# x3 transposed by VectorE blocks and a round trip through DRAM, in place of TensorE transposes

## What was changed

x3 is written to `cur` as before. VectorE then transposes it in 32x32 blocks into `hid`'s first half, one transfer puts that into a scratch tensor in DRAM, and a second brings it back with blocks crossed over the partitions, into `hid`'s second half. ScalarE takes the high part from there, GpSimd (no longer VectorE) the low part. The product Y has the same matmuls, with its left operand read as contiguous 128 columns. All turn strings, the order of some steps and the order of the loads at the start are replaced.

```diff
 STEPS_PE:  ... hT0, hT1, ... x2T, Sa, S, P1, agga, agg, x3T, Ya, Y, s_row, Ra, R      (before)
 STEPS_PE:  ... hT1, hT0, ... x2T, Sa, P1, S, agg, agga, Ya, Y, s_row, Ra, R           (after)
 STEPS_DV:  x3Tl becomes x3B;  STEPS_GP:  x3Tl added after rs3
 TURNS_SP, the repeating part:  a0 x0 o0 a1 x1 o1 a2 x2 o2 a3 x3 o3                    (before)
 TURNS_SP, the repeating part:  t0 o3 b0 a0 x0 t1 o0 b1 a1 x1 t2 o1 b2 a2 x2 t3 o2 b3 a3 x3   (after)
 TURNS_PE, the end:  2132322332 2333223232 3232333333 33333                            (before)
 TURNS_PE, the end:  1323200223 0333330101 1221213323 233                              (after)
...
+        def after_both(one, other, q, it):
+            return max(after(one, q, it), after(other, q, it), key=lambda wait: wait[1])
...
+        B = 32
+        S = P // B
+        scratch = per_lane(lambda q: nc.dram_tensor(f"blocks{q}", [P, T * F], F32).ap())
+        turned = [hid[q][:, 0:T, :].rearrange("p t f -> p (t f)") for q in range(LANES)]
+        crossed = [hid[q][:, T:2 * T, :].rearrange("p t f -> p (t f)") for q in range(LANES)]
+        x3_T = per_lane(lambda q: [v[:, :, :].rearrange("p t n -> p (t n)")
+                                   .rearrange("p (t k n) -> p t k n", t=T, k=T) for v in op[q]])
+        x3_parts = per_lane(lambda q: [v.rearrange("p t k (a b) -> p (t k) a b", a=S) for v in x3_T[q]])
+        x3_home = per_lane(lambda q: crossed[q].rearrange("p (a c b) -> p c a b", a=S, b=B))
...
+            def blocks_away(q, it):
+                sp.wait_ge(*after("x3B", q, it))
+                sp.dma_start(scratch[q][:, :], turned[q]).then_inc(blocks_out[q], 16)
+
+            def blocks_home(q, it):
+                sp.wait_ge(blocks_out[q], it.count(16, 16))
+                sp.dma_start(crossed[q].rearrange("p (a e) -> p a e", a=S),
+                             scratch[q].rearrange("(a b) (s e) -> (b s) a e", b=B, s=S)).then_inc(blocks_back[q], 16)
...
-            def x3_transpose(q, it):
-                pe.wait_ge(*after("x3", q, it))
-                cur_transpose(q)
+            def product_y(q, t, passes, start=True, stop=True):
+                for i, j in passes:
+                    for k in range(T):
+                        last = nc.tensor.matmul(
+                            ps[q][:, t, 0:F + 2], x3_T[q][i][:, t, k, :], wp[j][:, k, 0:F + 2],
+                            start=start and (i, j, k) == (*passes[0], 0),
+                            stop=stop and (i, j, k) == (*passes[-1], T - 1))
+                return last
...
             def y3_start(q, it):
                 weights_split(it, "w", "v")
                 pe.wait_ge(*after("x3Th", q, it))
-                product(banks(q)[1:], op[q], wp, T, F + 2, passes=LEFT_HIGH, stop=False).then_inc(pe_done[q], 1)
+                product_y(q, 1, LEFT_HIGH, stop=False).then_inc(pe_done[q], 1)
...
             def y3_end(q, it):
                 pe.wait_ge(*after("x3Tl", q, it))
-                product(banks(q)[1:], op[q], wp, T, F + 2, passes=LEFT_LOW, start=False)
-                product(banks(q)[:1], op[q], wp, T, F + 2).then_inc(pe_done[q], 1)
+                product_y(q, 1, LEFT_LOW, start=False)
+                product_y(q, 0, LEFT_HIGH, stop=False)
+                product_y(q, 0, LEFT_LOW, start=False).then_inc(pe_done[q], 1)
...
+            def x3_high(q, it):
+                act.wait_ge(blocks_back[q], it.count(16, 16))
+                nc.scalar.activation(x3_parts[q][0], x3_home[q], ACT.Copy).then_inc(sc_done[q], 1)
...
+            def x3_blocks(q, it):
+                dve.wait_ge(*after("x3", q, it))
+                nc.vector.transpose(turned[q].rearrange("p (s c b) -> p s c b", s=S, b=B),
+                                    cur[q][:, :, :].rearrange("p t f -> p (t f)")
+                                    .rearrange("p (c b s) -> p s c b", s=S, b=B)).then_inc(dv_done[q], 1)
...
+            def x3_low(q, it):
+                pool.wait_ge(*after("x3Th", q, it))
+                less(x3_parts[q][1], x3_home[q], x3_parts[q][0]).then_inc(gp_done[q], 1)
```

## The computation

```python
def _L2_gnn_ref(x, adj, W):
    deg = jnp.sum(adj, axis=-1, keepdims=True)
    agg = jnp.einsum('bij,bjf->bif', adj, x) / jnp.maximum(deg, EPS)
    return jax.nn.relu(jnp.einsum('bnf,of->bno', jnp.concatenate([x, agg], axis=2), W))
...
def _L3_gnn_ref(x, A_shape, w, a):
    y = x @ w
    s = y @ a
    A = s[..., :, None] + s[..., None, :]
    A = jnp.tanh(A / 8.0) * 8.0
    A = jnp.where(A >= 0, A, 0.1 * A)
    A = jnp.exp(A) * A_shape
    A = A / jnp.sum(A, axis=-1, keepdims=True)
    A = A * jnp.sum(A_shape, axis=-1, keepdims=True)
    return A @ x @ w
...
    x = _layernorm(x + _L0_gnn_ref(...), axis=-1)    # hypergraph layer, two convolutions
    x = _layernorm(x + _L1_gnn_ref(...), axis=-1)    # three GCN layers
    x = _layernorm(x + _L2_gnn_ref(x, adj, W), axis=-1)       # gives x3
    x = _layernorm(x + _L3_gnn_ref(x, adj, w, a), axis=-1)
```

## The kernel as it stood

| | before |
|---|---|
| measured, median of three | 961.45 us |
| profiled execution | 959.66 us, its span 957.9 us |
| TensorE busy | 904.5 us (94%) |
| VectorE, ScalarE, GpSimd busy | 712.7 (74%), 657.0 (69%), 497.8 us (52%) |
| chain that ended last | TensorE 81%, ScalarE 7%, GpSimd 5%, VectorE 3% |
| DMA of the main queue | 28.72 MB, 10.1% of 16 engines' span |

### One profiled run, no edit

How to read it: one execution, slowest core, us unless ns; L and a number is a source line. 1 busy time by engine, 2 the same in 40 slices (tenths; PEclk the granted TensorE clock), 3 DMA queues, 4 the chain that set the end, 5 groups by cost and what they waited for, 6 DMA issues and landing times.

```text
span 957.9 us, 18601 instructions
## 1 busy us (share of the span) xinstructions
PE 904.5 (94%) x6992; PEld 869.9 (91%) x6992; DVE 712.7 (74%) x2065; ACT 657.0 (69%) x1255; POOL 497.8 (52%) x596
## 2 busy tenths in 40 slices
PE   5799999999999999999999999999999999999763
PEld 4689999999999999999999999999999999999662
DVE  4557877887787778777877877787778777777642
ACT  4457777777777777677777767777777767776532
POOL 2656555445565655556555545565645556554311
PEclk9999999999999999999999999999999999999975
DMA  8000011110010111001011101001111001010000
GB/s 233 4 1 13 23 34 35 34 33 25 24 31 27 34 35 34 24 24 33 23 34 35 34 26 33 23 24 33 34 34 35 23 25 33 23 34 12 13 11 11
DMA packets 30057, 29.90 MB, mean 31 GB/s; under 512 B 2320, under 2 KB 29584, under 8 KB 29968
## 3 DMA queue, kind: packets, MB, share of 16 engines
q1 hardware_dynamic: 29968, 28.72, 10.1%
HBM read 20.32 MB, written 8.39 MB: 30 GB/s over the span
## 4 chain that ended last, share of the span: by engine, by line
PE 81%; ACT 7%; POOL 5%; DVE 3%; issue 2%; DMA 0%; POOLq 0%; ACTq 0%; DVEq 0%
PE ps L314 74%; POOL op_low L933 5%; PE ps L457 3%; ACT hid L591 3%; PE ps L412 3%; ACT op_high L550 2%; PE ps L498 1%; ACT cur L529 1%; DVE stats L774 0%; ACT op_high L581 0%; POOL small L1004 0%; DMA adj<-in_adjT_dram 0%; ACT hid L600 0%; DVE small L791 0%; DVE tmp L867 0%
## 5 line engine op out<-in xcount | busy, mean ns | idle before, releaser
L1004 POOL TENSOR_TENSOR small<-small,minus_half 128x2 f32<-128x2 f32 x160 | 111.8, 699 | 240.9 <-DVE small L783 240.8
L748 DVE TENSOR_TENSOR op_low<-ps,op_high 128x512 fp32r<-128x512 f32 x192 | 130.9, 682 | 91.5 <-ACT op_high L581 91.5
L581 ACT ACTIVATE op_high<-ps 128x512 fp32r<-128x512 f32 x192 | 114.1, 594 | 118.2 <-PE ps L314 98.4
L933 POOL TENSOR_TENSOR op_low<-hid,op_high 128x512 fp32r<-128x512 f32 x96 | 124.2, 1294 | 53.6 <-ACT op_high L550 53.6
L933 POOL TENSOR_TENSOR rows_low<-cur,rows_high 128x512 fp32r<-128x512 f32 x64 | 76.6, 1197 | 91.3 <-ACT rows_high L544 91.1
L529 ACT ACTIVATE cur<-tmp,small 128x256 f32<-128x256 f32 x192 | 104.5, 592 | 20.4 <-DVE small L791 17.8
L774 DVE BATCH_NORM_STATS2 stats<-tmp 128x6 f32<-128x256 f32 x256 | 96.1, 418 | 3.2
L591 ACT ACTIVATE hid<-ps,c_t 128x256 f32<-128x256 f32 x128 | 53.3, 467 | 48.7 <-PE ps L314 48.7
L550 ACT ACTIVATE op_high<-hid 128x512 fp32r<-128x512 f32 x96 | 60.7, 632 | 10.3 <-DVE hid L810 8.2
L933 POOL TENSOR_TENSOR aT_low<-adj,aT_high 128x512 fp32r<-128x512 f32 x32 | 41.4, 1295 | 37.1 <-ACT aT_high L536 37.0
L314 PE MATMUL ps<-W2T_high,big_high 128*128 128x256 f32 x256 | 52.2, 286 | 4.4 <-DVE W2T_low L682 4.4
(11 more groups left out here) (165 smaller groups left out, 2943.4 us busy)
## 6 DMA issues: line engine op xcount, KB each, us to landing
adj<-in_adjT_dram SPq DMA_DIRECT2D x32, 256.0 KB, 2.6
cur<-in_x_dram SPq DMA_DIRECT2D x32, 256.0 KB, 2.7
out_dram<-hid SPq DMA_DIRECT2D x32, 256.0 KB, 2.1
tmp<-in_C_dram SPq DMA_DIRECT2D x3, 256.0 KB, 8.8
raw_W<-in_W1T_dram SPq DMA_DIRECT2D x1, 512.0 KB, 5.7
raw_W<-in_W2T_dram SPq DMA_DIRECT2D x1, 512.0 KB, 8.0
raw_WT<-in_WT_dram SPq DMA_DIRECT2D x1, 512.0 KB, 7.6
b_t<-in_b_dram SPq DMA_DIRECT2D x1, 256.0 KB, 6.4
```

The lines of the kernel that those rows point to most:

```text
L581: nc.scalar.activation(op[q][0][:, :, :], bank[q][0], ACT.Copy).then_inc(sc_done[q], 1)
L748: nc.vector.tensor_tensor(op[q][1][:, :, :], bank[q][0], f32(op[q][0][:, :, :]), ALU.subtract).then_inc(dv_done[q], 1)
L933: return nc.gpsimd.tensor_tensor(dst, whole, f32(high), ALU.subtract)
L1004: nc.gpsimd.tensor_tensor(col(q, RS), mv(q)[:, :, 1], minus_half[:, :], ALU.pow)\
```

## Forecast, written ahead of the run

TensorE, busy for 114.50 of 115 us in the middle, was taken as the limit. 961 us less 13 for the transposes taken out, plus 3 for the tail, gave 951 us, range 936 to 985.

## Timing with the edit

The kernel now needs 1.2% more time.

After the change the kernel takes 972.36 us (median; 971.78 to 973.07) against 961.59 us before in the same comparison: 1.0116 times as long, 95% interval 1.0091 to 1.0141. It is slower, by 10.8 us. The profiled execution has a span of 969.9 us.

A forecast was written before the change was run, and what follows sets the result against it.

The forecast's parts named there:

- The step that failed: TensorE's fixed list in the middle: whatever is taken out shortens the period, as long as no step waits for its input.
- The gap ahead of Y: Aggregation to the Y product: about 12 to 13 us of latency, against 16 turns of other lanes, about 12 us.
- The rival: Transfers some 1.5 us longer than the gap allows in 32 passes, TensorE stands still: about 990 us; slower 0.32.
- The saving: Four transposes taken out of TensorE's work in each of 32 passes: 0.37 to 0.47 us each, 12 to 15 in all.
- end: The run's tail: can't hide the transfers as well, lanes end closer together; 2 to 4 us lost on balance.
- VectorE's block transpose: Added to VectorE for x3: an estimated 0.7 to 1.0 us, within its spare time.

## Looking back

### Why the prediction was wrong

**The main cause is the new order of turns.** With the order changed and x3 still transposed on TensorE, the kernel took 989.94 us, against 961.59 before and 972.36 with the whole change. In the middle of the run (from the second to the 25th of the 32 stores) a pass takes 27.62 us in the old order, 29.07 in the new order with TensorE's transposes, and 28.64 in the new order with the detour: the order costs 1.45 us a pass, and the detour in its place gives 0.43 back. Over these 23 passes that is 23.6 us lost. Up to the second store another 3.1 us are lost, and the end gives 14.7 back.

**What the order does** is seen in the chain that ended last of the changed kernel, over one pass (start, length, us):

```profile
391.21 7.31 PE ps L341 x50
...
403.36 5.86 PE ps L341 x48
...
409.25 0.60 ACT rows_high L645
409.84 0.53 ACT op_high L584
...
410.44 1.28 POOL op_low L977
411.73 0.66 POOL small L1052
...
412.41 0.17 DVE small L829
...
412.60 1.01 ACT hid L563 x2
...
414.12 0.57 ACT op_high L615
...
415.22 0.80 ACT big_high L602 x2
416.02 0.80 ACT big_low L602 x2
416.82 0.72 ACT hid L625 x2
...
417.57 0.63 ACT op_high L584
418.20 1.01 ACT cur L563 x2
419.20 0.53 ACT op_high L584
```

It closes on itself every 28.6 us: 18.0 us of TensorE (391.21 to 409.22) and 10.6 us of steps of ScalarE, GpSimd and VectorE, through all four lanes, until Vh (a high part that ScalarE writes) lets TensorE begin `ya`, the product that ends the first layer. In those 10.6 us TensorE's list has about 9.7 us of other turns to play; it is idle for the rest, three times a pass. The three products that begin behind these waits also run 0.23 to 0.27 us longer each than before the change. In the kernel before, the same chain holds 2.9 us of other engines a pass:

```profile
402.32 0.85 ACT hid L591 x2
...
403.20 0.64 ACT op_high L550
...
403.91 1.31 POOL op_low L933
...
405.26 8.38 PE ps L314 x68
```

Those three steps are X1f, X1h and X1l of a single lane, in sequence; all else of the pass is TensorE.

**The step that failed** was the test that no step in TensorE's list has to wait. The prediction held that under this condition whatever is taken out of the list shortens the period, and it looked at one gap only, the one ahead of Y; waits that the new order makes elsewhere stood at nothing in its sum. The gap ahead of Y was counted rightly: 16 turns of other lanes (13.9 us on average in the trace, 12 forecast), and TensorE's weight loads waited only 1.7 us for x3 in 24 passes. But turns put into one gap of a fixed list are taken from another. Between R (the attention's product, the last of a lane's pass) and `ya` (of another lane), TensorE's list had 18 to 20 turns before (13.9 us in one pass, from R's reciprocal at 399.96 to 413.85) and 13 after (11.0 us, 380.19 to 391.21). In that gap the finished lane's norm, its next graph's incidence, and the other lanes' copies S2h and X2h (high parts in the second GCN convolution), Vh and x3 itself have to be done, one behind the other in ScalarE's list. TensorE's weight loads waited 1.5 us a pass there, for S2h, X2h and Vh, where they had waited 0.3 us a pass in all.

Averaged over the middle of ScalarE's timeline, from start to start, the way from x3 to its high part grew from 2.0 to 7.4 us. The way from the attention's high part to the lane's last norm, `out`, shrank from 10.1 to 6.9. A lane's whole loop is four periods, 110.5 us before and 114.6 after.

That this gap, and no other part of the new order, sets the period is read from the chain above; no run widened it. One run bears on it: with ScalarE's `out`, a step in this gap, cut from 1.09 to 0.68 us the changed kernel took 963.28 us, the wait for S2h went from 11.0 to 0.7 us, and a pass took 0.29 us less. Cutting another ScalarE copy in the gap by 0.42 us as well gave nothing more (963.70), as VectorE's and GpSimd's series is nearly as long.

**The rival** named for a slower result, transfers late by 1.5 us a pass so that TensorE stands still at Y, is refuted: TensorE waited 1.7 us for x3 in 24 passes, not 1.5 us in each, and with both transfers left out and the other engines' lists kept, the kernel took 983.45 us, more than with them. (The rival's own sum, 961 and 48 less 13, is 996 and not 990.)

**The saving was sized rightly**: 0.37 to 0.47 us were forecast for each of 32 passes, 12 to 15 us in all. The four transposes take 0.44 us of TensorE's time a pass in the trace of before, and in the new order the kernel with the detour is 0.43 us a pass faster than the one with TensorE's transposes. The **end** had the wrong sign: 2 to 4 us of loss were allowed for, and from the 25th store on 14.7 us were gained. That the measured time lies inside the stated range is owed to this: with the forecast loss in place of the gain it would have been about 990 us (an estimate: 972 and 14.7 and 3).

**Why the turns had to be laid anew** is shown by the detour put into the old order, with its narrower gap at Y: 1,177.94 us, with TensorE standing still for 4.8 us in a pass until x3's high part is there. The detour needs a wide gap at Y, and this order with the wide gap is short elsewhere. Whether an order exists that has both gaps wide enough was not tried and stays open.

### What to carry to other kernels

Where engines play fixed lists for several lanes, widening the gap of an added latency does not yet pay for it. Look for the gap that was narrowed to pay for it, and add up there what the other engines must do in series against the turns that the busiest engine has left: the waits come up there, at steps that have nothing to do with the change. Separate "new order" from "new mechanism" with one run that has the order alone.

### What was not expected of the hardware

VectorE's `nb1`, a 128x2 operation on two SBUF operands, took 0.16 us when GpSimd was idle and 1.24 us when it started 0.06 us after a 1.29 us GpSimd subtraction of two SBUF operands, and ended with it. The Trainium skill's page "SBUF — State Buffer", section "SBUF: two separate sides", says that VectorE and GpSimd share one pair of ports as an exclusive lock, which a VectorE operation with two SBUF inputs contends for when GpSimd reads SBUF. The trace of the kernel without the transfers agrees: 400.83 and 1.29 us for the one, 400.89 and 1.24 us for the other.

Of TensorE's clock: with the detour in the old order TensorE waited 5.9 us (390.71 to 396.64), and its granted clock from 395 to 402 us was 0.53, near the lower of its two levels (1.2 GHz); this came in every pass of the middle. In the changed kernel TensorE waited three times a pass, at most 0.6 us at a time, and the granted clock stayed at 1.00 from 100 to 815 us.

VectorE's block transpose of 128x512 f32 took 1.12 us where an elementwise operation of that size takes about 0.69; the prediction had allowed 0.7 to 1.0. TensorE's four transposes, each 272 ns by itself in the profile of before, overlap so far that they cost 0.44 us a pass together.
